# Second expert product of a routed feed-forward layer by Strassen's scheme on 2x2 blocks, with the weights moved in quarters

**Profile.** The page is one execution under the profiler, slowest core; times in us unless marked ns, Lnnn a source line. Parts: engine busy times, 40 slices in busy tenths (PEclk is TensorE's granted clock), DMA queues, the critical chain, the costliest instruction groups (busy, mean ns, idle before and its releaser), DMA issues.

```text
span 433.3 us, 5149 instructions
## 1 busy us (share of the span) xinstructions
PE 411.5 (95%) x2028; PEld 324.5 (75%) x2028; DVE 215.9 (50%) x358; ACT 165.1 (38%) x204; POOL 53.6 (12%) x84
## 2 busy tenths in 40 slices
PE   0699799999999999999999999999999999999997
PEld 0345555788888888888888888888888888888885
DVE  4989768565563322345871643345533233455211
ACT  3867665444442204444750144445331044453000
POOL 3878830010000000000100110000000000000000
PEclk9999999999999999999999999999999999999999
DMA  8990009732343431210010497323534213101111
GB/s 308 413 407 37 3 19 375 286 98 98 99 145 97 147 97 50 97 48 2 25 50 24 143 365 269 98 97 97 156 91 154 86 49 98 48 2 48 48 50 48
DMA packets 23322, 52.80 MB, mean 122 GB/s; under 512 B 1760, under 2 KB 1792, under 8 KB 23296
## 3 DMA queue, kind: packets, MB, share of 16 engines
q1 hardware_dynamic: 22592, 50.34, 33.8%
q0 software_dynamic: 640, 2.10, 1.2%
q10 hardware_dynamic: 64, 0.02, 0.0%
HBM read 48.26 MB, written 4.19 MB: 121 GB/s over the span
## 4 chain that ended last, share of the span: by engine, by line
PE 86%; POOL 6%; DVE 3%; DMA 2%; issue 1%; SPq 0%; ACT 0%; POOLq 0%; DVEq 0%
PE ps L1260 40%; PE ps L1242 40%; PE ps L1046 2%; DMA xres<-in_x_dram 2%; POOL ctxq L348 2%; DVE bn L624 1%; POOL hbuf L364 1%; PE ps L1083 1%; POOL q L356 1%; POOL ctxu L342 1%; PE ps L1069 1%; POOL q_rstd L321 1%; POOL h_rstd L329 1%; PE ps L1100 0%; PE ps L977 0%
## 5 line engine op out<-in xcount | busy, mean ns | idle before, releaser
L1260 PE MATMUL ps<-w_hi,act_hi 128*128 128x512 f32 x256 | 100.0, 391 | 0.0
L1242 PE MATMUL ps<-hT_hi,w_hi 128*128 128x512 f32 x256 | 99.9, 390 | 0.0
L1260 PE MATMUL ps<-w_hi,act_lo 128*128 128x512 f32 x256 | 99.6, 389 | 0.0
L1260 PE MATMUL ps<-w_lo,act_hi 128*128 128x512 f32 x256 | 99.6, 389 | 0.0
L1242 PE MATMUL ps<-hT_hi,w_lo 128*128 128x512 f32 x256 | 99.6, 389 | 0.0
L1242 PE MATMUL ps<-hT_lo,w_hi 128*128 128x512 f32 x256 | 99.6, 389 | 0.0
L785 DVE TENSOR_TENSOR w_lo<-raw,w_hi 128x1024 fp32r<-128x1024 f32 x64 | 78.0, 1222 | 11.9 <-ACT w_hi L515 11.9
L515 ACT ACTIVATE w_hi<-raw 128x1024 fp32r<-128x1024 f32 x64 | 65.8, 1055 | 43.3 <-PE ps L1260 28.6
L582 ACT ACTIVATE scratch<-ps,b1T 128x512 f32<-128x512 f32 x32 | 22.1, 690 | 143.4 <-PE ps L1242 143.4
L920 DVE SCALAR_TENSOR_TENSOR xres<-ps,gate,xres 128x512 f32<-128x512 f32 x32 | 24.0, 750 | 89.4 <-PE ps L1260 89.3
L897 DVE TENSOR_TENSOR act_lo<-scratch,act_hi 128x512 fp32r<-128x512 f32 x32 | 22.2, 693 | 92.7 <-ACT act_hi L584 89.4
(11 more groups left out here) (135 smaller groups left out, 269.3 us busy)
## 6 DMA issues: line engine op xcount, KB each, us to landing
raw<-in_L_ffn_w_dram SPq DMA_DIRECT2D x64, 512.0 KB, 4.1
raw<-in_ctx_dram SPq DMA_DIRECT2D x16, 512.0 KB, 12.5
xres<-in_x_dram SPq DMA_DIRECT2D x8, 512.0 KB, 10.8
hbuf<-in_L_ffn_b_dram SPq DMA_DIRECT2D x4, 512.0 KB, 7.3
out_dram<-xres POOLq DMA_DIRECT2D x8, 256.0 KB, 2.5
out_dram<-xres SPq DMA_DIRECT2D x8, 256.0 KB, 2.0
small<-in_L_xattn_x_scale_dram ACTq DMA_DIRECT2D x2, 0.0 KB
small<-in_L_xattn_x_zp_dram ACTq DMA_DIRECT2D x2, 0.0 KB
```

The source lines that it names most:

```text
L1242: last = T.matmul(ps[:, G1_BANK + f % 2, :], w[j][:, k, fs], h[:, k, :], start=n == 0, stop=n == 3 * KT - 1)
L1260: last = T.matmul(ps[:, G2_BANK + m % 2, :], a[:, k, tok], w[j][:, k, :], start=n == 0, stop=n == 3 * KT - 1)
```

**Timings so far.**

| | before |
|---|---|
| time, median of 3 | 435.63 us |
| profiled execution: its time, its span | 434.99 us, 433.3 us |
| granted TensorE clock, mean | 1.0 |
| PE busy | 411.5 us, 95% of the span, 2028 matmuls |
| DVE busy | 215.9 us, 50%, 358 instructions |
| ACT busy | 165.1 us, 38%, 204 instructions |
| POOL busy | 53.6 us, 12%, 84 instructions |
| DMA | 52.80 MB, mean 122 GB/s |
| chain that ended last | PE 86%, POOL 6%, DVE 3%, DMA 2% |

**Computes.**

```python
B, S, D = 2, 512, 1024          # NUM_EXPERTS, TOP_K = 3, 2; all fp32
x = x + fake_quant(layernorm(x)) @ fake_quant(ctx)            # [2,512,1024] @ [2,1024,1024]
h = layernorm(x)
text_strength   = mean(abs(h[:, vision_len:, :]));  vision_strength = mean(abs(h[:, :vision_len, :]))
router_input = concatenate([h, text_strength / (vision_strength + 1e-8)], -1)
gate_scores = softmax(router_input @ gate_w + gate_b)
top_val, top_idx = top_k(gate_scores, 2);  top_val /= sum(top_val) + 1e-8
for i in range(2):                                            # each of the two chosen experts
    j = top_idx[:, 0, i]                                      # by token 0, one expert for the whole sequence
    act = (tanh, gelu, silu)[j](h @ w1[j] + b1[j])            # [512,1024] @ [1024,1024]
    moe_out += top_val[..., i:i+1] * (act @ w2[j] + b2[j])    # [512,1024] @ [1024,1024]
x = x + moe_out
```

**Patch.** The second product of each pair is computed on 2x2 blocks: 2 blocks of 256 tokens by 2 of 512 features, times 2x2 blocks of 512x512 weights. Seven block products take the place of eight, each of 2 token tiles x 4 feature blocks x 3 matmuls = 24 matmuls. Their operands are two plain blocks of the activations (a_hi 0 and 1) and four sums or differences (S1 to S4), built by VectorE in place in the fp32 activations, and three plain weight blocks and four combinations (T1 to T4), built by VectorE in place in the raw weights. Every combination is split anew into high and low part by ScalarE and VectorE. Partial results stay in PSUM in three pairs of banks (X, Y, Z): a later product goes on accumulating on the same bank, and after each product VectorE adds the bank's present contents, times the gate, to one residual tile per token tile, so 14 such additions for 8 in a pair.

All weights now move in quarters (512x512, two chunks of 128x1024) through four slots: four quarters of w1 and seven operands of the second product in a pair, so 22 chunks to split instead of 16. The raw buffer holds four quarters; the transfers of the next pair's w1 wait until the quarters derived in the same place have been split. The bias is added earlier in pairs 1 to 3. In pair 1 the h tiles of the second sequence are normalized by GpSimd instead of VectorE, and the transposes and the gate product are spread differently over the products.

```diff
 LOGIT_BANK = 5
-TURN_BANK = 0
-RATIO_BANK = 1
+TURN_BANK = [0, 4]
+RATIO_BANK = [1, 4]
 G1_BANK = 4
-G2_BANK = 6
+X_BANK = 6
+Y_BANK = 0
+Z_BANK = 2
+PRODUCTS = [(0, X_BANK, True, 0, 0),
+            (1, Y_BANK, True, 0, 0),
+            (0, X_BANK, False, 0, 1),
+            (2, Z_BANK, True, 2, 1),
+            (1, X_BANK, False, 2, 1),
+            (0, Z_BANK, False, 0, 1),
+            (2, X_BANK, False, 2, 0)]
+NP = len(PRODUCTS)
+SLOTS = 4
+QUARTERS = 4 + NP
...
+            def load_quarter(p, r, v, rows, half):
+                for c in range(2):
+                    slot = 2 * r + c
+                    sp.dma_start(raw[:, slot, :].rearrange("p (k n) -> p k n", k=2),
+                                 v[:, bass.ds(rows + 2 * c, 2), half * H:(half + 1) * H]
+                                 ).then_inc(raw_in[slot], 16)
+            def load_w1(p, q, e):
+                if p == 0:
+                    for slot in (2 * q, 2 * q + 1):
+                        sp.wait_ge(ctx_quant[CTX_ENGINE[RAW + slot]], CTX_COUNT[RAW + slot])
                 else:
-                    sp.wait_ge(w_lo_ready, i - RAW + 1)
-                sp.dma_start(raw_chunk(n), w_v[:, bass.ds(e * KT + 2 * g, 2), (j % 2) * H:(j % 2 + 1) * H]
-                             ).then_inc(raw_in[n % RAW], 16)
+                    last = (7, 8, 9, 10)[q]
+                    sp.wait_ge(w_lo_ready, 2 * (QUARTERS * (p - 1) + last) + 2)
+                load_quarter(p, q, w1_v, e * KT + 4 * (q % 2), q // 2)
+            def load_w2(p, q, e):
+                sp.wait_ge(w_lo_ready, 2 * (QUARTERS * p + q) + 2)
+                block_row, half = ((0, 0), (0, 1), (1, 1), (1, 0))[q]
+                load_quarter(p, q, w2_v, e * KT + 4 * block_row, half)
...
@@ -280,10 +320,15 @@
             for p in range(PAIRS):
                 sp.wait_ge(sel_ready, p + 1)
                 e = sp.value_load(expert[0:1, p:p + 1], min_val=0, max_val=NE - 1)
-                for n in range(UNITS * CH):
-                    load_weights(p, n, e)
-                    if n == RAW:
-                        sp.dma_start(b2row, b2[bass.ds(e, 1), :].to_broadcast([P, D])).then_inc(b2_in, 16)
+                load_w1(p, 0, e)
+                load_w1(p, 1, e)
+                if p:
+                    sp.wait_ge(b2_used, TT * p)
+                sp.dma_start(b2row[:], b2[bass.ds(e, 1), :].to_broadcast([P, D])).then_inc(b2_in, 16)
+                load_w1(p, 2, e)
+                load_w1(p, 3, e)
+                for q in range(4):
+                    load_w2(p, q, e)
             store_results(sp, 1)
         @block.gpsimd
...
+            def second_h_tile(t):
+                i = TT + t
+                if t == 0:
+                    pool.wait_ge(b2_used, TOP_K * TT)
+                else:
+                    pool.wait_ge(hT_ps, i)
+                pool.wait_ge(h_rstd_ready, i + 1)
+                G.tensor_scalar(b2row[:], xres[:, i, :], h_rstd[:, i:i + 1], h_shift[:, i:i + 1],
...
-            def w_hi_chunk(p, n):
-                u, g = n // CH, n % CH
-                i = p * UNITS * CH + n
-                act.wait_ge(raw_in[n % RAW], raw_count(CTXN + i))
-                nc.scalar.activation(w_hi[u % 2][:, 2 * g:2 * g + 2, :], raw_chunk(n), ACT.Copy
-                                     ).then_inc(w_hi_ready, 1)
+            def w_hi_chunk(n, c):
+                p, q = n // QUARTERS, n % QUARTERS
+                if p > 0 and q < 4:
+                    act.wait_ge(g2_done, 2 * NP * (p - 1) + 2 * (q + 4))
+                elif p == 0 and q in (2, 3):
+                    act.wait_ge(attn_done, B * TT)
+                elif q in (4, 5):
+                    act.wait_ge(g1_done, p * KT + TT)
+                elif q in (6, 7):
+                    act.wait_ge(g1_done, p * KT + KT)
+                elif q > 7:
+                    act.wait_ge(g2_done, 2 * NP * p + 2 * (q - 7))
+                t_sum = {8: 1, 6: 2, 10: 3, 7: 4}.get(q)
+                if t_sum:
+                    act.wait_ge(t_ready, 4 * p + t_sum)
+                else:
+                    act.wait_ge(raw_in[2 * REGION[q] + c], 16 * (2 + 2 * p + (1 if q < 4 else 2)))
+                nc.scalar.activation(w_hi[n % SLOTS][:, 2 * c:2 * c + 2, :], region(q)[:, 2 * c:2 * c + 2, :],
+                                     ACT.Copy).then_inc(w_hi_ready, 1)
+            def w_hi_quarter(n):
+                for c in range(2):
+                    w_hi_chunk(n, c)
+            def s1_hi(p, k):
+                act.wait_ge(s1_ready, TT * p + k + 1)
+                nc.scalar.activation(a_hi[2][:, k, :], act_f[:, k, 2 * P:4 * P], ACT.Copy).then_inc(s1_hi_ready, 1)
+            def late_hi(p, j):
+                act.wait_ge(g2_done, 2 * NP * p + 2 * (j + 1))
+                if j == 0:
+                    act.wait_ge(s2_ready, TT * p + TT)
+                    dst, src = a_hi[0], act_f[:, 0:4, 2 * P:4 * P]
+                elif j == 1:
+                    act.wait_ge(s3_ready, TT * p + TT)
+                    dst, src = a_hi[1], act_f[:, 0:4, 0:2 * P]
+                elif j == 2:
+                    act.wait_ge(s4_ready, TT * p + TT)
+                    dst, src = a_hi[0], act_f[:, 4:8, 0:2 * P]
+                else:
+                    act.wait_ge(act_ready, KT * p + KT)
+                    dst, src = a_hi[2], act_f[:, 4:8, 2 * P:4 * P]
+                nc.scalar.activation(dst[:], src, ACT.Copy).then_inc(late_hi_ready, 1)
             with nc.allow_non_contiguous_dma(reason="small operands"):
...
@@ -574,33 +674,52 @@
                     with act.If(e == ee):
                         nc.scalar.preload_act_table(EXPERT_ACT[ee])
                         for f in range(KT):
-                            j, g = f // TT, f % TT
                             act.wait_ge(g1_done, p * KT + f + 1)
-                            if f >= 2:
-                                act.wait_ge(act_lo_ready, p * KT + f - 1)
+                            if f == 0 and p > 0:
+                                act.wait_ge(late_lo_ready, 4 * p)
                             bias = b1T[:, ee * KT + f:ee * KT + f + 1]
-                            nc.scalar.activation(scratch[:, f % 2, :], ps[:, G1_BANK + f % 2, :], EXPERT_ACT[ee],
+                            nc.scalar.activation(act_f[:, f, :], ps[:, G1_BANK + f % 2, :], EXPERT_ACT[ee],
                                                  bias=bias)
-                            nc.scalar.activation(act_hi[:, f, :], ps[:, G1_BANK + f % 2, :], EXPERT_ACT[ee],
-                                                 bias=bias).then_inc(act_ready, 1)
-                            if j == 1 and g == 0:
-                                act.wait_ge(g1_done, p * KT + TT)
-                            if p == 0 and f == 0:
+                            if f == 0 and p == 0:
                                 act.wait_ge(attn_done, B * TT)
-                            w_hi_chunk(p, CH * (j + 1) + g)
-                act.wait_ge(g1_done, p * KT + 2 * TT)
-                for g in range(CH):
-                    w_hi_chunk(p, CH * 3 + g)
-                if s == 1 and b == 0:
-                    for t in range(TT):
-                        sum_h(1, t)
-                        split_h(1, t)
+                            nc.scalar.activation(a_hi[f // TT][:, f % TT, :], ps[:, G1_BANK + f % 2, 0:2 * P],
+                                                 EXPERT_ACT[ee], bias=bias).then_inc(act_ready, 1)
+                            if f > TT:
+                                s1_hi(p, f - TT - 1)
+                            if f == 0 and p == 0:
+                                w_hi_quarter(2)
+                            if f == 0:
+                                w_hi_quarter(QUARTERS * p + 3)
+                            if f == 3:
+                                w_hi_quarter(QUARTERS * p + 4)
+                            if f == 4:
+                                w_hi_quarter(QUARTERS * p + 5)
+                            if p == 1 and f < TT:
+                                sum_h(1, f)
+                q = QUARTERS * p
+                if p == 1:
+                    split_h(1, 0)
+                    split_h(1, 1)
+                s1_hi(p, 3)
+                w_hi_quarter(q + 6)
+                late_hi(p, 0)
+                if p == 1:
+                    split_h(1, 2)
+                w_hi_quarter(q + 7)
+                late_hi(p, 1)
+                if p == 1:
+                    split_h(1, 3)
+                w_hi_quarter(q + 8)
+                late_hi(p, 2)
+                w_hi_quarter(q + 9)
+                if p == 1:
                     gate_logits(1)
                     gate_exp(1)
+                late_hi(p, 3)
+                w_hi_quarter(q + 10)
                 if p + 1 < PAIRS:
-                    act.wait_ge(g2_done, p * KT + TT)
...
-            def w_lo_chunk(p, n):
-                u, g = n // CH, n % CH
-                dve.wait_ge(w_hi_ready, p * (UNITS * CH) + n + 1)
```

(305 more changed lines are left out.)

75 lines of the change are left out of this document (43 added, 32 removed).

**Estimate beforehand.** TensorE was taken to set the time in the pairs, with VectorE below it: 435.6 us less 21.7 for 96 matmuls gives 413.9, plus 3.5 of waiting makes 417.4 us, range 414 to 425.

**After the run.** Faster: a run takes 4.7% less time than it did.

The changed kernel takes 415.19 us, the median of 4 runs (414.31 to 416.16), beside 435.65 us for the kernel before, the median of 4 runs too. The ratio is 0.953, with a 95% interval of 0.951 to 0.956: 20.5 us faster.

A forecast was written before the change was run, and what follows sets the result against it.

The forecast's parts named there:

- The main term: Expert products on TensorE: 24 matmuls fewer in each pair, 96 in all at 0.226 us, 21.7 us off the chain.
- full gain: Whole kernel: all 21.7 us of the removed matmuls come off 435.6 us, giving 413.9 us before any waiting.
- VectorE stays hidden: Expert pairs: VectorE has 69 us of work in a pair of 81, about 38.5 in a second product of 38.
- The small steps of 256 columns: VectorE in each pair: 28 small steps, estimated at 0.43 us each, so 12 us.
- a weight sum: VectorE in each pair: four sums of weights, estimated at twice 1.22 us each, 9.8 us together.
- the weights of the fourth and the seventh product: Second product of a pair: these two weight operands were expected to be ready just in time.
- The waits: TensorE in the pairs: about half a microsecond in a normal pair, about 2 us in pair 1, 3.5 us added.
- The cause named for pair 1's wait: Pair 1: VectorE's low parts of h (5.5 us) and the router come on top, giving about 2 us of waiting.
- The way to a slower kernel: Second products: last five weight operands each serial behind the product before, 6.9 us instead of 5.4, 444 us; slower: chance 0.07.

**Why the prediction was right, and which of its steps missed.**

**The main cause.** The kernel went from 435.65 to 415.19 us because TensorE does 96 matmuls fewer and TensorE sets the time in the expert products. The chain of the work that ended last shows each second product at 38.08 us for 168 matmuls where it was 43.52 us for 192, 5.44 us less in each of four pairs. Leaving 96 matmuls out of the kernel before took 22.2 us off it (413.4 us); putting 96 into the changed kernel brought it to 436.3 us, within 0.3% of the 435.6 us before. The rest of the change, taken together, gains nothing: it costs about 1.8 us.

**The main term was right.** The prediction had 0.226 us a matmul from the chain's shares and 21.7 us in all, hence 413.9 us at full gain. The trace has 0.2267 us and 21.8 us.

**VectorE stays hidden: right, and nearer to the edge than its busy share tells.** The prediction put VectorE's work at about 69 us of a pair of 81 and at 38.5 us in a second product of 38. A low part is what is left of an operand when its rounded high part is taken away; VectorE computes it. Busy times by stage in the changed kernel, for pair 2's first product, with its wait, and its second product (stretch, length, PE, PEld, DVE, ACT, POOL busy, granted clock, DMA share, GB/s):

```profile
245.50:290.50 45.00, 44.03 (x194) 36.15 (x194) 33.67 (x51) 18.14 (x26) 1.08 (x2) 1.00 0.45 168
290.50:328.60 38.10, 38.10 (x169) 31.56 (x169) 34.12 (x40) 23.98 (x26) 0.00 (x0) 1.00 0.40 131
```

Pair 2 has 33.7 + 34.1 = 67.8 us of VectorE's work in 83.1 us, and 34.1 us in a second product; 2.4 us, the last quarter's low parts, are done in the next pair's first product. The small steps of 256 columns were estimated at 0.43 us and have a median of at most 0.43, and a weight sum, estimated at 2.44 us, took 2.29 us (one of the 16 took 3.03). The prediction had the weights of the fourth and the seventh product come just in time. They come with 2.3 to 2.7 us to spare. A product starts on the first half of its weight quarter and comes to the second half six matmuls (1.4 us) later. In pair 2 the fourth product starts at 306.8 us (290.49 plus three products of 5.44) and needs the second half at 308.2; the two low parts are ready at 304.4 and 305.5:

```profile
303.15 2.36 DVE L892 TENSOR_TENSOR w_lo<-raw,w_hi 128x1024 fp32r<-128x1024 f32 x2
```

With 4.9 us of repeated work added to each second product the kernel took 421.24 us, 1.5 us a pair more on average, and with 14.6 us added it took 461.5 us, 11.6 us a pair more. Pair by pair, about 4 us are free in pairs 2 and 3, 3 us in pair 0, and 1.6 to 2.7 us in pair 1; what comes on top appears nearly in full.

The Trainium skill (VectorE: DVE Perf Modes, the section on the TRN2 errata) gives an fp32 operation of two tensors (N + 151)/0.96 ns for N columns. The trace agrees: estimates by it are 1224 ns at 1024 columns for 1219 measured, 2291 at 2048 for about 2290, and 424 at 256 for means of 417 to 426 ns in four of the six groups of small steps. The other two groups have means of 475 and 481 ns, since they hold the three steps that took 1.28 to 1.33 us while GpSimd worked on a tile of h.

**The waits were overrated: this term was mis-sized.** The prediction added 3.5 us to the full gain, half a microsecond in each normal pair and about 2 us in pair 1. Measured are none in pairs 0, 2 and 3. Pair 1, up to the second product of pair 2, gave back 1.43 us, and 0.46 us, which the sum did not have, stand ahead of the expert part. That is 1.9 us in the trace, and 1.3 us by the medians (415.2 - 413.9). So the time came 2.2 us under the 417.4 forecast and inside the range of 414 to 425.

**The cause named for pair 1's wait was the wrong one.** The prediction charged pair 1's wait to VectorE, whose router steps and low parts of h were to come on top. That the 2 us it gave were near the 1.43 us measured is luck. What the chain shows is a transfer. The seven products leave 60 matmuls after the router's last product where eight left 72, so pair 2's weights are wanted 2.7 us sooner after their expert is chosen, about 11 us instead of 14. In that stretch 2 MB of weights share the DMA engines with the bias, the next quarters and the first sequence's output stores, and the fourth chunk took 11.4 us. Four of these stores are issued within 7 us of the first load; in the kernel before it was two in the 10.8 us in which the same four chunks came in. With the stores held back until the four chunks were in, the fourth one landed 3.9 us earlier, TensorE did not wait, and the kernel took 413.6 us, 1.24 us less from pair 0's second product to the end. So the stores are shown as a cause; that the shorter cover is the other one is worked out from the chains and was not tried alone.

The Trainium skill (DMA: Bandwidth & Descriptors, the section on issuing engines not being separate queues) says that transfers started by different engines run on the same 16 DMA engines and interleave. This case's runs agree: with the stores issued by GpSimd held back, the fourth load issued by SyncE was there 8.1 us after the first of the four was issued, and with them in flight 13.2 us after it.

**The way to a slower kernel did not come about.** The prediction named a serial chain, in which each weight operand goes through sum, high part and low part only behind the product before it, and 444 us. In the trace the sums run ahead: three of the four are done in the first product, and with all four cut to one column the products had the same lengths (414.55 us in all). VectorE can be made the limit, though, by the amount of its work and not by such a chain: with 14.6 us more for it in each second product it holds 39% of the chain that ended last, and the kernel, at 461.5 us, is slower than before.

**What stays open.** The expert part starts later in the changed kernel and its variants: pair 0's second product starts at 116.7 to 118.0 us in their six traces, and at 116.4 and 116.1 us in the kernel before and in the one with 96 matmuls left out. That is the other part of the 1.8 us; which instruction of the attention part it comes from was not isolated, and with one trace of each kernel some of it may be scatter.

**What to carry to other kernels.**

Where the chain is nearly all TensorE, matmuls taken away pay in full, and work given to a half-idle engine is free only up to its reserve in the tightest stage. Count that reserve stage by stage, since an engine 80% busy over the span was within 2 to 4 us a pair of being the limit here. And a shorter stage also shortens the cover of every transfer that is decided inside it: look at what is loaded from a choice made late in the stage, and at which stores can wait until it has landed.

**What the runs showed of the hardware that had not been expected.**

In the run with 14.6 us more for VectorE in each second product, in which TensorE waits 10.7 to 13 us a pair, the granted clock fell in two of the four pairs. Its mean was 0.985 over the run and 1.0 in the changed kernel. In pair 0's second product, where TensorE was busy 37.2 of 45.4 us, the mean was 0.96: 1.00 from 135 to 145 us, with TensorE busy for 5.8 us of the ten, and 0.83 in the ten behind them, so a part of these ran at the lower of its two levels, 1.2 instead of 2.4 GHz. In pair 2's second product it was busy 40.1 of 48.8 us and the clock stayed at 1.00, and so it did in the profiled execution with 4.9 us more instead. What decides between the two cases was not found (the columns are those of the stages above):

```profile
116.80:162.20 45.40, 37.24 (x150) 28.45 (x148) 43.76 (x47) 23.89 (x26) 0.00 (x0) 0.96 0.24 82
315.20:364.00 48.80, 40.14 (x170) 31.02 (x169) 47.11 (x50) 23.89 (x26) 0.00 (x0) 1.00 0.28 96
```

VectorE and GpSimd ran slower side by side. All four times that GpSimd normalized a tile of h in the changed kernel, work that the change had given it, one VectorE instruction beside it took 0.7 to 0.9 us longer than the others of its kind: a weight sum 3.03 us for 2.29, and three steps of 256 columns 1.28 to 1.33 us for 0.43. Two of GpSimd's four took 3.2 us where the other two took 1.2 and 1.3. It cost no time here, as TensorE did not wait for either. One of the four (start us, us, instruction):

```profile
194.87 1.21 POOL L412 TENSOR_SCALAR b2row<-xres,h_rstd,h_shift 128x1024 f32<-128x1024 f32 x1 [3.17 <-PE ps L1282]
195.02 1.33 DVE L927 TENSOR_TENSOR a_lo<-act_f,a_hi 128x256 fp32r<-128x256 f32 x1 [1.46 <-ACT a_hi L685]
```
